# GpSimd makes the low half of the down weights in two instructions of 512 columns instead of one of 1024

## The chip, the core and the metric

The program runs on one core of one Trainium2 chip. The metric is the device time of one execution in microseconds (us); of a kernel that is run several times the median counts. Each engine of the core works through its own list of instructions in order: TensorE (PE in the rows; PEld is its loading of weights), VectorE (DVE), ScalarE (ACT), GpSimd (POOL) and SyncE (SP, which here only issues transfers). They wait for one another by semaphores.

## The reference

One layer on 2 x 1024 tokens of width 512, in float32. The tokens are normalised, and an attention (with an index that keeps 128 keys per query) and a mixture of eight experts both work on the normalised tokens; both results are added to the input. The change lies in the experts:

```python
def _L0_ffn_ref(x, gate_w, w1, w2, w3):
    router_probs = jax.nn.softmax(x_flat @ gate_w, axis=-1)
    topk_w, topk_idx = jax.lax.top_k(router_probs, TOP_K)      # 2 of 8
    ...
    h = jax.lax.ragged_dot(x_rep_sort, w1, group_sizes)        # 512 -> 1792
    h = jax.nn.silu(h) * jax.lax.ragged_dot(x_rep_sort, w3, group_sizes)
    out_sort = jax.lax.ragged_dot(h, w2, group_sizes)          # 1792 -> 512
```

## The kernel before

Each product in float32 is made from three matmuls (`three`, L551 to L553): every operand is split into a high part of reduced precision and a low part, the rest, and high x high, high x low and low x high are added up. So each weight that comes in must be split before TensorE can use it: ScalarE copies the high part, and another engine subtracts it from the weight to get the low part.

The expert stage is the last third of the program (from about 2218 us). The tokens are sorted by expert into 27 blocks: 12 big ones of two row tiles of 128 tokens and 15 small ones of one. Big and small take turns, and three small ones follow at the end, so that the last four blocks are all small. A block goes through its expert's inner width of 1792 in seven chunks of 256 columns. One row tile in one chunk is a unit: a chunk of a big block has two units, one of a small block has one.

For each chunk SP loads 1.5 MB of weights into one of four slots of `we` (L600): 2048 columns of up weights and 1024 of down weights. The slot is free again when the low halves of the chunk four before are made. Then

- ScalarE copies the high halves: `wgu_hi`, two instructions of 1024 columns (L1006, `up_hi`), and `wdn_hi`, one of 1024 (L1014, `down_hi`);
- VectorE subtracts for the up weights: `wgu_lo`, two instructions of 1024 (L1210, `up_lo`), one for each half, with a signal after each;
- GpSimd subtracts for the down weights: `wdn_lo`, one instruction of 1024 (L1714, `down_lo`). It is the only thing that GpSimd does in this stage.

Both subtractions read two operands from SBUF, the weight and its high half.

The order on each engine is written out by `moe_step(k, n)`, once per unit n. TensorE: the up products of unit n + 2 (12 matmuls in two halves, each of which waits for its `wgu_lo`), the transposes of unit n + 1 (L1977), the down products of unit n (6 matmuls, which wait for `wdn_lo` of the chunk); in one or two units of a block also the turning of a row tile of the next block (L1955). VectorE: `hf` of unit n + 1 (L1500), `hT_lo` of unit n (L1504), in some units the low part of a turned row tile `xeT` (L1493) or the block's output `ye` (L1511), and when a chunk closes the two `wgu_lo` of the chunk two units ahead of the next. `hf`, `hT_lo`, `xeT_lo` and `ye` read one operand from PSUM. ScalarE: the gate of unit n + 1 (`sg`, L992), `hT_hi` of unit n (L998), `wgu_hi`, and then `wdn_hi` of the chunk that takes the slot of the one just used. There are four slots of `wdn`, so the down weights are made three chunks ahead of their use.

Of the kernel before, what the change touches and what calls it, by code (L numbers as in the profile page):

```python
# [9 lines left out]
ALU = mybir.AluOpType  # L10
# [5 lines left out]
B, S, D = 2, 1024, 512  # L16
# [24 lines left out]
NRING = 4  # L41
NDOWN = 4
UP_HALF = KD * MC
# [162 lines left out]
def build(nc, io):  # L206
# [6 lines left out]
    with ctx:  # L213
        evs = {"act": [], "dve": [], "pool": [], "pe": [], "sp": []}

        def ev(name, owner, credit=0, step=1):
            e = Ev(ctx.enter_context(nc.semaphore(name)), credit, step)
            evs[owner].append(e)
            return e
# [8 lines left out]
        def place(name, shape, dt=F32):  # L228
            t = nc.alloc_sbuf_tensor_at(name, shape, dt, offset=cursor[0])
            cursor[0] += (int(np.prod(shape[1:])) * 4 + 31) // 32 * 32  # L230
            return t

        def pair(name, shape):

            return place(name + "_hi", shape, F32R), place(name + "_lo", shape, F32R)
# [137 lines left out]
        we = place("we", [P, NRING, 2 * KD * MC + 2 * D])  # L373
# [4 lines left out]
        wdn = pair("wdn", [P, NDOWN, 2 * D])  # L378
# [133 lines left out]
        wdnlo_ok = ev("wdnlo_ok", "pool", NRING)  # L512
# [58 lines left out]
        def plain(part):  # L571
            return part.bitcast(F32)
# [974 lines left out]
        def _(pool):  # L1547
# [163 lines left out]
            def down_lo(k, chunk):  # L1711
                slot = chunk % NDOWN
                pool.wait_ge(wdnhi_ok.sem, wdnhi_ok.at(chunk + k * NDOWN))
                pool.tensor_tensor(wdn[1][:, slot, :], we[:, chunk % NRING, 2 * UP_HALF:], plain(wdn[0][:, slot, :]), ALU.subtract).then_inc(wdnlo_ok.sem, wdnlo_ok.step)  # L1714

            with pool.Fori(0, NBLK * KC // NDOWN) as k:
                for chunk in range(NDOWN):
                    down_lo(k, chunk)
            for chunk in range(NBLK * KC // NDOWN * NDOWN, NBLK * KC):
                down_lo(0, chunk)  # L1720
# [361 lines left out]
```

## Time and profile before

| | us |
|---|---|
| median of three runs | 3562.39 (3562.1 to 3566.07) |
| profiled execution, device time | 3560.91 |
| its span, first to last instruction | 3558.7 |
| TensorE busy | 3047.4 (86% of the span) |
| L1714 on GpSimd, 189 instructions, busy | 495.5 (mean 2.622) |
| L1210 on VectorE, 378 instructions, busy | 644.5 (mean 1.745) |

The profiled execution is 1.5 us below the median. Busy times alone don't tell which engine sets the time, since the stages have different limits: the windows of single blocks and the chain of waits do. A duration in the trace runs from an instruction's start to its end and holds what it waits for in between, so that the same form can have very different durations. VectorE's rows overlap by some 0.08 us from one to the next. In a window's row stand its length and then the busy time, with the number of instructions, of PE, PEld, DVE, ACT and POOL, the granted TensorE clock as a share of 2.4 GHz, the busy share of the DMA engines and GB/s.

### The profile page before, as it was taken

What the parts mean: (1) busy time and instruction counts of PE and PEld (TensorE: products, weight loads), DVE (VectorE), ACT (ScalarE), POOL (GpSimd) and SP (SyncE); (2) the same over time, 40 slices, a digit from 0 to 9 for tenths busy, and PEclk for the clock granted to TensorE, in tenths of its full rate; (3) what the DMA queues carried; (4) which work ended last, traced back from release to release, by engine and by line L of the source; (5) the groups of instructions that cost most, each with busy time, mean ns of one, the idle gap of its engine ahead of it and who ended that gap; (6) DMA issues with size and microseconds to landing.
All of it is one profiled execution on the core that took longest, in us unless ns stands there. A gap on an engine that the chain in (4) does not pass through costs nothing.

```text
span 3558.7 us, 51738 instructions
## 1 busy us (share of the span) xinstructions
PE 3047.4 (86%) x15012; PEld 2518.4 (71%) x15012; DVE 2490.3 (70%) x4135; ACT 1678.6 (47%) x3046; POOL 1361.6 (38%) x996
## 2 busy tenths in 40 slices
PE   5677446766999999899999988999999999999993
PEld 4565435555888887778888876777777777777762
DVE  4799989997888788346555532665666666666696
ACT  3344223333555555235555542555555555555562
POOL 4454233442443434333333332433334333333355
PEclk9899668878999999999999998999999999999997
DMA  5200120002111111520100025666666666666686
GB/s 203 88 15 22 35 84 9 11 11 95 45 52 47 52 45 57 199 71 25 33 24 28 24 74 214 250 238 219 245 235 251 240 252 231 235 243 244 239 315 248
DMA packets 100386, 467.24 MB, mean 131 GB/s; under 512 B 11280, under 2 KB 18448, under 8 KB 73872
## 3 DMA queue, kind: packets, MB, share of 16 engines
q1 hardware_dynamic: 86480, 423.45, 32.9%
q0 software_dynamic: 6848, 29.36, 2.2%
q10 hardware_dynamic: 6912, 12.59, 1.0%
q8 instruction: 79, 1.29, 0.2%
q14 instruction: 67, 0.55, 0.0%
HBM read 394.58 MB, written 70.78 MB: 131 GB/s over the span
## 4 chain that ended last, share of the span: by engine, by line
PE 51%; DVE 27%; issue 14%; ACT 2%; DMA 2%; POOL 2%; DVEq 1%; SPq 0%; POOLq 0%; ACTq 0%
PE banks L551 16%; PE banks L553 16%; PE banks L552 15%; DVE wgu_lo L1210 7%; DVE acc L1321 6%; DVE m L1179 2%; PE banks L1886 2%; DVE acc L1187 2%; DVE PT_lo L1420 1%; PE banks L1977 1%; DVE turned L1309 1%; DVE probs L1403 1%; DVE hf L1500 1%; DVE scaled L1307 1%; DVE hT_lo L1504 1%
## 5 line engine op out<-in xcount | busy, mean ns | idle before, releaser
L1714 POOL TENSOR_TENSOR wdn_lo<-we,wdn_hi 128x1024 fp32r<-128x1024 f32 x189 | 495.5, 2622 | 810.5 <-ACT wdn_hi L1014 810.5
L1210 DVE TENSOR_TENSOR wgu_lo<-we,wgu_hi 128x1024 fp32r<-128x1024 f32 x378 | 644.5, 1745 | 46.2 <-ACT wgu_hi L1006 35.5
L1657 POOL TENSOR_SCALAR probs<-probs,rinv 128x128 f32<-128x128 f32 (+6 forms) x224 | 349.7, 1568 | 693.5 <-DVE rinv L1409 693.5
L1006 ACT ACTIVATE wgu_hi<-we 128x1024 fp32r<-128x1024 f32 x374 | 374.6, 1056 | 0.0
L992 ACT ACTIVATE sg<-banks 128x256 f32<-128x256 f32 x273 | 105.1, 385 | 532.2 <-PE banks L553 532.2
L1500 DVE TENSOR_TENSOR hf<-banks,sg 128x256 f32<-128x256 f32 x273 | 114.2, 418 | 311.5 <-ACT sg L992 295.6
L551 PE MATMUL banks<-wgu_hi,xeT_even_hi 128*128 128x512 f32 x728 | 291.9, 401 | 34.9 <-issue 15.0
L1403 DVE CUSTOM_DVE_ANT_0 probs<-banks,acc 128x128 f32<-128x128 f32 (+7 forms) x256 | 192.1, 751 | 175.5 <-PE banks L553 175.2
L1321 DVE SCALAR_TENSOR_TENSOR acc<-relu,iw,acc 128x256 f32<-128x256 f32 (+6 forms) x224 | 297.8, 1385 | 9.1 <-ACT relu L850 7.1
L553 PE MATMUL banks<-wgu_hi,xeT_even_lo 128*128 128x512 f32 x728 | 288.2, 396 | 0.0
L552 PE MATMUL banks<-wgu_lo,xeT_even_hi 128*128 128x512 f32 x728 | 287.4, 395 | 0.0
L919 ACT ACTIVATE PT_hi<-banks 128x512 fp32r<-128x512 f32 (+3 forms) x384 | 187.6, 489 | 205.3 <-PE banks L1886 204.5
L551 PE MATMUL banks<-ikT_hi,iqT_hi 128*128 128x512 f32 (+3 forms) x352 | 139.5, 396 | 135.7 <-ACT relu L850 134.3
L1420 DVE TENSOR_TENSOR PT_lo<-banks,PT_hi 128x512 fp32r<-128x512 f32 (+3 forms) x384 | 208.1, 550 | 67.2 <-ACT PT_hi L919 66.5
L551 PE MATMUL banks<-wdn_hi,hT_hi 128*128 128x512 f32 x546 | 236.9, 434 | 0.0
L877 ACT ACTIVATE probs<-probs,nmax 128x128 f32<-128x128 f32 (+7 forms) x256 | 198.1, 774 | 66.7 <-DVE nmax L1403 66.6
L553 PE MATMUL banks<-wdn_hi,hT_lo 128*128 128x512 f32 x546 | 215.6, 395 | 0.0
L552 PE MATMUL banks<-wdn_lo,hT_hi 128*128 128x512 f32 x546 | 214.2, 392 | 0.0
L1014 ACT ACTIVATE wdn_hi<-we 128x1024 fp32r<-128x1024 f32 x189 | 199.1, 1054 | 10.4 <-PE banks L553 10.4
L1615 POOL TENSOR_TENSOR iy<-scaled,turned 128x512 f32<-128x512 f32 x64 | 105.9, 1654 | 254.5 <-DVE turned L1309 254.5
L1886 PE MATMUL banks<-ident,probs 128*128 128x128 f32 x1152 | 192.3, 276 | 9.5 <-ACT probs L889 5.4
L551 PEld LDWEIGHTS banks<-wgu_hi,xeT_even_hi 128*128 128x128 f32 x728 | 139.3, 191 | 75.6 <-issue 30.7
(287 smaller groups left out, 8464.2 us busy)
## 6 DMA issues: line engine op xcount, KB each, us to landing
we<-in_we SPq DMA_DIRECT2D x189, 1536.0 KB, 7.4
oT_d<-oT SPq DMA_DIRECT2D x64, 256.0 KB, 2.1
oT_raw<-oT_d SPq DMA_DIRECT2D x32, 512.0 KB, 3.3
wh_raw<-in_wh SPq DMA_DIRECT2D x32, 320.0 KB, 2.9
xs_d<-zero SPq DMA_DIRECT2D x13, 768.0 KB, 9.5
ys_d<-ye SPq DMA_DIRECT2D x39, 256.0 KB, 5.0
ow_raw<-in_ow SPq DMA_DIRECT2D x32, 256.0 KB, 3.5
xe_even<-xs_d SPq DMA_DIRECT2D x26, 256.0 KB, 6.0
```

The lines of the kernel that those rows point to most:

```text
L551: pe.matmul(out, left[0], right[0], start=start, stop=False, skip_group_check=True)
L552: pe.matmul(out, left[0], right[1], start=False, stop=False, skip_group_check=True)
L553: return pe.matmul(out, left[1], right[0], start=False, stop=stop, skip_group_check=True)
L1006: act.activation(wgu[0][:, chunk % 2, half, :], we[:, r, half * UP_HALF:half * UP_HALF + UP_HALF], ACT.Copy).then_inc(wguhi_ok.sem, wguhi_ ...
L1014: act.activation(wdn[0][:, chunk % NDOWN, :], we[:, r, 2 * UP_HALF:], ACT.Copy).then_inc(wdnhi_ok.sem, wdnhi_ok.step)
L1210: dve.tensor_tensor(wgu[1][:, q, half, :], we[:, r, half * UP_HALF:half * UP_HALF + UP_HALF], plain(wgu[0][:, q, half, :]), ALU.subtract). ...
L1321: dve.scalar_tensor_tensor(a, relu[:, r, 0:EXT[i]], iw[:, i, bass.ds(h, 1)], a, ALU.mult, ALU.add).then_inc(acc_ok.sem, acc_ok.step)
L1403: dve.tensor_tensor_reduce(probs[:, OFF[i]:OFF[i + 1]], scores_psum(i % 2, EXT[i]), acc[:, OFF[i]:OFF[i + 1]], -SCALE, 3.0e38, ALU.add, AL ...
L1420: dve.tensor_tensor(PT[1][:, jj % 3, lo:512], banks[:, shared_bank(u, o), lo:512], plain(PT[0][:, jj % 3, lo:512]), ALU.subtract).then_inc ...
L1657: pool.tensor_scalar(a, a, rinv[:, i:i + 1], None, ALU.mult).then_inc(p_norm.sem, p_norm.step)
L1714: pool.tensor_tensor(wdn[1][:, slot, :], we[:, chunk % NRING, 2 * UP_HALF:], plain(wdn[0][:, slot, :]), ALU.subtract).then_inc(wdnlo_ok.se ...
L1886: last = pe.transpose(out[:, (i - 4 * s) * P:(i - 4 * s + 1) * P], probs[:, OFF[i] + kt * P:OFF[i] + kt * P + P], ident[:])
```

## The change

The subtraction for the down weights is cut into two instructions of 512 columns that follow each other on GpSimd. The first waits for `wdn_hi` as before; only the second signals that the low half is there. What is computed stays the same, and so does the order of all other instructions.

```diff
             def down_lo(k, chunk):
                 slot = chunk % NDOWN
                 pool.wait_ge(wdnhi_ok.sem, wdnhi_ok.at(chunk + k * NDOWN))
-                pool.tensor_tensor(wdn[1][:, slot, :], we[:, chunk % NRING, 2 * UP_HALF:], plain(wdn[0][:, slot, :]), ALU.subtract).then_inc(wdnlo_ok.sem, wdnlo_ok.step)
+                pool.tensor_tensor(wdn[1][:, slot, 0:D], we[:, chunk % NRING, 2 * UP_HALF:2 * UP_HALF + D], plain(wdn[0][:, slot, 0:D]), ALU.subtract)
+                pool.tensor_tensor(wdn[1][:, slot, D:], we[:, chunk % NRING, 2 * UP_HALF + D:], plain(wdn[0][:, slot, D:]), ALU.subtract).then_inc(wdnlo_ok.sem, wdnlo_ok.step)
```

## Rows read from the trace of the kernel before

**Rows 1.** Windows: a small block, a big one, the last small ones.

```profile
2288.60:2314.70 26.10, 23.98 (x111) 18.54 (x110) 26.10 (x23) 19.33 (x28) 13.85 (x6) 1.00 0.85 319
2323.00:2384.00 61.00, 61.00 (x284) 49.97 (x283) 33.03 (x47) 31.52 (x53) 18.95 (x7) 1.00 0.57 210
3371.00:3488.00 117.00, 107.11 (x474) 81.21 (x473) 117.00 (x99) 82.89 (x119) 59.99 (x23) 1.00 0.85 310
```

**Rows 2.** Chain of waits in a small block: start, us, engine, line.

```profile
2684.60 0.41 DVE hf L1500
...
2710.86 0.50 PE banks L551
```

**Rows 3.** Timeline of VectorE and GpSimd in a big block: start, us, idle before.

```profile
2661.13 0.42 DVE L1500 TENSOR_TENSOR hf<-banks,sg 128x256 f32<-128x256 f32 x1 [0.73 <-ACT sg L992]
...
2665.46 0.42 DVE L1500 TENSOR_TENSOR hf<-banks,sg 128x256 f32<-128x256 f32 x1 [3.58 <-ACT sg L992]
...
2666.71 2.36 DVE L1210 TENSOR_TENSOR wgu_lo<-we,wgu_hi 128x1024 fp32r<-128x1024 f32 x2 [0.49 <-ACT wgu_hi L1006]
...
2668.65 2.67 POOL L1714 TENSOR_TENSOR wdn_lo<-we,wdn_hi 128x1024 fp32r<-128x1024 f32 x1 [5.99 <-ACT wdn_hi L1014]
```

**Rows 4.** Timeline of VectorE in a small block: pairs one, two, five.

```profile
2685.26 4.57 DVE L1210 TENSOR_TENSOR wgu_lo<-we,wgu_hi 128x1024 fp32r<-128x1024 f32 x2
...
2690.42 4.47 DVE L1210 TENSOR_TENSOR wgu_lo<-we,wgu_hi 128x1024 fp32r<-128x1024 f32 x2
...
2695.48 0.68 DVE L1493 TENSOR_TENSOR xeT_even_lo<-banks,xeT_even_hi 128x512 fp32r<-128x512 f32 x1
...
2706.24 4.56 DVE L1210 TENSOR_TENSOR wgu_lo<-we,wgu_hi 128x1024 fp32r<-128x1024 f32 x2
```

**Rows 5.** Timeline, the fifth pair: VectorE's two instructions apart, and GpSimd's.

```profile
2706.24 1.21 DVE L1210 TENSOR_TENSOR wgu_lo<-we,wgu_hi 128x1024 fp32r<-128x1024 f32 x1
...
2707.38 3.43 DVE L1210 TENSOR_TENSOR wgu_lo<-we,wgu_hi 128x1024 fp32r<-128x1024 f32 x1
...
2706.53 3.19 POOL L1714 TENSOR_TENSOR wdn_lo<-we,wdn_hi 128x1024 fp32r<-128x1024 f32 x1 [3.69 <-ACT wdn_hi L1014]
```

**Rows 6.** Timeline, the fourth pair: VectorE's first instruction, and GpSimd's.

```profile
2700.95 2.97 DVE L1210 TENSOR_TENSOR wgu_lo<-we,wgu_hi 128x1024 fp32r<-128x1024 f32 x1
...
2700.45 2.40 POOL L1714 TENSOR_TENSOR wdn_lo<-we,wdn_hi 128x1024 fp32r<-128x1024 f32 x1 [2.30 <-ACT wdn_hi L1014]
```

**Rows 7.** Two lines of GpSimd, 1024 and 512 columns: ns shortest/median/longest.

```profile
L1714 POOL TENSOR_TENSOR wdn_lo<-we,wdn_hi x189: 2338/2672/3410, 2218.3 to 3493.1; 128x1024 fp32r<-128x1024 f32 x189
...
L1703 POOL TENSOR_TENSOR ow_lo<-ow_raw,ow_hi x32: 1262/1805/2257, 1432.7 to 2187.7; 128x512 fp32r<-128x512 f32 x32
```

**Rows 8.** Timeline of the index stage: two GpSimd instructions in a row, VectorE waiting.

```profile
245.26 1.32 POOL L1559 TENSOR_TENSOR wi_lo<-wi_raw,wi_hi 128x384 fp32r<-128x384 f32 x1
246.54 1.75 POOL L1620 TENSOR_TENSOR iqT_lo<-iy,iqT_hi 128x512 fp32r<-128x512 f32 x1
...
245.64 1.49 DVE L1321 SCALAR_TENSOR_TENSOR acc<-relu,iw,acc 128x512 f32<-128x512 f32 x1
```

**Rows 9.** Timeline of TensorE in the same small block, around its first wait.

```profile
2689.26 0.39 PE L553 MATMUL banks<-wgu_hi,xeT_odd_lo 128*128 128x512 f32 x1
2689.88 0.50 PE L551 MATMUL banks<-wgu_hi,xeT_odd_hi 128*128 128x512 f32 x1 [0.24 <-DVE wgu_lo L1210]
...
2691.59 0.60 PE L1955 MATMUL banks<-ident,xe_even 128*128 128x128 f32 x4
2691.95 0.48 PE L551 MATMUL banks<-wdn_hi,hT_hi 128*128 128x512 f32 x1
```

**Rows 10.** Timeline of VectorE: first and last pair of the last four blocks.

```profile
3371.04 4.55 DVE L1210 TENSOR_TENSOR wgu_lo<-we,wgu_hi 128x1024 fp32r<-128x1024 f32 x2
...
3493.20 4.49 DVE L1210 TENSOR_TENSOR wgu_lo<-we,wgu_hi 128x1024 fp32r<-128x1024 f32 x2
```

**Rows 11.** Waits of TensorE's weight loads, 2684 to 2720: us, times, longest.

```profile
PEld banks L551 <- DVE wgu_lo L1210: 3.8, 4, 1.3
```

## Prediction, made before the changed kernel ran

> **What bounds the kernel now.** I read the page first: TensorE is busy for most of the span, so the question is where it is not. The windows of the expert stage answer that. In a big block TensorE is busy in all of the window and VectorE in about half of it; in a small block, and in the four small blocks at the end, VectorE is busy without a gap and TensorE is not [rows 1]. The chain of waits says the same: in a small block it runs on VectorE from 2684.6 to 2710.8 and passes to TensorE only at 2710.86 [rows 2]. So TensorE bounds the big blocks, VectorE the small ones, and a change on GpSimd can matter only through VectorE.
>
> It does. In a big block the two L1210 instructions of a chunk (wgu_lo, 1024 columns each) take 2.36 us together, because GpSimd's L1714 starts when they are almost done. There `hf` rows that follow each other are 4.33 us apart: TensorE's pace for one unit [rows 3]. In a small block the same pair takes 4.57 and 4.56 us [rows 4]. Two placings show why. When VectorE is first, its first L1210 takes 1.21 us and the second 3.43; GpSimd's instruction began during the first and ends 0.9 us before the second [rows 5]. When GpSimd is first, VectorE's first takes 2.97 us and ends 1.07 after GpSimd [rows 6]. Instructions of these two engines that read two SBUF operands do not run beside each other here: one waits until the other is through. From here on I call what they take in turns the port.
>
> **The change, part by part.** One GpSimd instruction of 1024 columns becomes two of 512 with nothing between them; only the second signals.
>
> *GpSimd's own time.* An undisturbed 1024 takes 2.338 us, an undisturbed 512 (same operation and types, L1703) 1.262 [rows 7]. Two cost 2.524, so 0.19 us more per chunk. In big blocks that is hidden: GpSimd idles 6 us before its instruction [rows 3], the weights made are for three chunks ahead, and the load that waits for them (SP's L600, chunk n+4) is wanted long after. There I cost it at nothing; without that cover it would be 0.19 a chunk.
>
> *How long each holds the port.* A full 1024 lengthens VectorE's pair from 2.36 to 4.57, so it holds the port for 2.21. 512 columns fewer are 2.338 - 1.262 = 1.08 less, so a half holds it for 1.13. The ends: half of 2.21 = 1.11, and the whole undisturbed instruction, 1.26. I take 1.13, from the difference of two rows of the same operation.
>
> The Trainium skill (SBUF — State Buffer, section "SBUF: two separate sides") says that a GpSimd instruction takes a port pair shared with VectorE for all of the instruction. Taken to the letter a half would hold it for its full 1.26 us and the sum below would be 3525; the rows speak for a little less, since a 1024 would then hold 2.34 where the pair grows by 2.21.
>
> *Who gets the port at the new seam.* No row of this kernel shows two L1714 back to back with VectorE waiting, but the index stage has the same meeting: wi_lo (GpSimd, 245.26) is followed at 246.54 by iqT_lo with no gap, and VectorE's acc, begun at 245.64, is waiting. wi_lo ends at 246.58, acc at 247.13, and iqT_lo takes 1.75 us where 1.26 is its undisturbed time [rows 8, 7]: at the seam the waiting VectorE instruction went first, and GpSimd's next one waited for it. I take it that the order in a small block becomes first L1210, first half (A), second L1210, second half (B).
>
> *A chunk in a small block.* B now runs while VectorE does hf and hT_lo, which do not wait for the port. They last 0.67 us (a pair ends at 2685.26 + 4.57 = 2689.83, less the overlap of 0.08, and the next begins at 2690.42 [rows 4]), so 0.46 us of B is left when VectorE asks for the next L1210. GpSimd works in order, so the next A cannot pass B; VectorE has then been waiting and goes first again. The order keeps itself, and the chunk is the port's round: 2 x 1.14 + 2 x 1.13 = 4.55 us (1.14: half of 2.36 with the overlap out). Where VectorE also does xeT_lo (0.68 [rows 4]) or ye, B is covered in full and some 0.05 us is added. GpSimd's A must be ready before the first L1210 ends; ACT's wdn_hi releases L1714 today 0.29 us after that L1210's start [rows 5] or 0.50 before it [rows 6], so it is.
>
> *A small block between big ones.* Five pairs lie on the chain, from 2685.26 to the end of the fifth at 2706.24 + 4.56 = 2710.80: 25.54 us [rows 4]. After: 4 x 4.55 + 2 x 0.05 (two chunks turn a row tile) + the last pair (2.36 + 1.13) = 21.8, so VectorE is 3.75 us earlier. TensorE cannot use all of it. Its first wait ended at 2689.88; the matmul before began at 2689.26 and the pace is 0.23, so without that wait it had gone on at 2689.49 [rows 9]. Its last ended at 2710.86, four units later [rows 2]. Four units at 4.33 and two turnings of a row tile at 0.4 (0.36 from 2691.59 to 2691.95 [rows 9]) end at 2707.6. So 3.2 us is saved and TensorE is the next bound. Eleven such blocks: 35.2 us.
>
> *The last four small blocks* run as one: 25 pairs, the first at 3371.04, the last from 3493.20 to 3497.69 [rows 10], 126.65 us, 5.09 a chunk. After: 24 x 4.55 + 6 x 0.05 (six chunks hold xeT_lo or ye) + 3.49 = 113.0, 13.7 us less. TensorE's pace of 4.33 plus a seventh of 0.4, 4.39, lies below 4.55, so here the port stays the bound.
>
> *The sum.* 35.2 + 13.7 = 48.9 us. The profiled execution took 3560.91 (span 3558.7), the median of three is 3562.39, 1.5 above; I take the saving off the median: **3513 us**. With a hold of 1.26 the round is 4.80, a small block saves 2.7 and the end 7.8: 37.5 in all, 3525. With 1.11 it is 3512. If the end too ran at TensorE's pace, 4.39 a chunk, it would be 4 us less again, 3509.
>
> **The rivals.**
>
> *1. The port is not handed over at the seam (slower).* In the index stage GpSimd's second instruction had a semaphore to look at; A and B have none between them. If GpSimd asks for the port again before VectorE is let in, the two halves act as one instruction that is 0.19 us longer. Each of the 11 x 5 + 25 = 80 pairs on the chain then pays it, nothing hides it there, and the time is 3562 + 15 = 3577. It decides as soon as VectorE's second L1210 still takes 3.4 us or more. For it: the missing wait. Against it: short GpSimd instructions in a row each cost their start anew (two 512 cost 0.19 more than one 1024), and in that start the port can change hands.
>
> The Trainium skill (GPSIMD Engine Reference, section 2.1 Instruction dispatch) speaks for this rival: GpSimd's cores go on to the next instruction each by itself, with no barrier between instructions. No run here shows it yet.
>
> *2. GpSimd is first in many chunks.* With A, first L1210, B, second L1210, the pair ends as late as today. Of the five pairs in a small block two have VectorE first today (4.57 and 4.56). If only these two gain, 0.4 x 48.9 = 20, 3543. Against it is the argument above, that B holds GpSimd back.
>
> *3. The loads bound the end.* Each chunk's load waits for B, 1.13 us after the second L1210, where the second L1210 ends last today. At 5.09 a chunk the DMA engines are busy for 0.85 [rows 1], so they need 4.33 us a chunk, under 4.55. If latency made them late and the end stayed as it is: 3562 - 35 = 3527.
>
> *4. Nothing measurable.* VectorE is earlier but ACT or TensorE turns out to be as late: 3556 to 3569. Against it: TensorE's waits in a small block are for wgu_lo, 3.8 us [rows 11].
>
> **How the numbers follow.** Forecast (3500 to 3525) 0.64, rival 3 0.08, rival 2 0.08, rival 4 0.09, rival 1 0.11. Faster by over 0.2% (about 7 us, what a measurement here can tell from no change): 0.64 + 0.08 + 0.08 = 0.80; within it 0.09; slower 0.11. The range goes from 3500, a little under the 3509 without waits, to 3552, past rival 2; rivals 1 and 4 are left out, 0.20.
>
> **What would show it.** In the changed profile: GpSimd's expert instruction twice 189 times with 512 columns, 1.26 undisturbed; in small blocks VectorE's second L1210 near 2.3 us instead of 3.43, and the first near 1.7 (its rest of B); steps from pair to pair near 4.55 in the end, small blocks about 3 us shorter, big blocks unchanged; TensorE's waits for wgu_lo in small blocks nearly gone. A second L1210 of 3.5 us or more, or a pair still at 4.5, proves the seam wrong; pairs that shorten with TensorE still waiting would prove the chain wrong.

## The result, and the profile after

The changed kernel takes 3504.22 us (median of four runs, 3501.02 to 3507.83), the kernel before 3562.24 in its own four (3558.58 to 3566.07). The ratio is 0.9837, with a 95% interval from 0.982 to 0.9854: 58 us less by the medians. By the spans of the two profiled executions it is 3558.7 - 3504.2 = 54.5 us, and these are the microseconds that the traces can place (the profiled execution of before lies 1.3 us under its median, that of the changed kernel, 3506.65, 2.4 over). 3513 was predicted.

The page of the changed kernel first: busy time of each engine, the chain that ended last, and three of the costliest groups (in a group: busy time, mean ns of one, idle time before it).

```profile
PE 3032.3 (87%) x15012; PEld 2525.1 (72%) x15012; DVE 2425.7 (69%) x4135; ACT 1678.5 (48%) x3046; POOL 1510.3 (43%) x1185
...
PE 60%; DVE 21%; issue 11%; ACT 2%; POOL 2%; DMA 2%; DVEq 1%; SPq 0%; POOLq 0%; ACTq 0%
...
L1210 DVE TENSOR_TENSOR wgu_lo<-we,wgu_hi 128x1024 fp32r<-128x1024 f32 x378 | 579.5, 1573 | 45.9 <-ACT wgu_hi L1006 35.4
L1714 POOL TENSOR_TENSOR wdn_lo<-we,wdn_hi 128x512 fp32r<-128x512 f32 x189 | 312.4, 1653 | 609.2 <-ACT wdn_hi L1014 608.9
...
L1715 POOL TENSOR_TENSOR wdn_lo<-we,wdn_hi 128x512 fp32r<-128x512 f32 x189 | 341.7, 1808 | 0.0
```

GpSimd's part is now L1714 and L1715, 654 us in place of 495.5: by the prediction's 0.19 us for a second start some 36 us of the growth are starts (189 x 0.19), the rest is waits inside the instructions. VectorE's L1210 is 65 us shorter in sum (644.5 before). TensorE is not busier than it was; it stands less.

The windows that answer to [rows 1], of a small block, a big one and most of the end:

```profile
2668.80:2691.00 22.20, 22.20 (x108) 18.37 (x107) 22.20 (x23) 18.38 (x28) 18.86 (x10) 1.00 0.89 335
2700.00:2760.00 60.00, 60.00 (x281) 49.25 (x280) 31.10 (x46) 30.67 (x52) 20.88 (x14) 1.00 0.60 216
3327.00:3435.00 108.00, 105.53 (x481) 82.91 (x480) 108.00 (x102) 83.94 (x120) 95.08 (x47) 1.00 0.90 337
```

In the small block TensorE is now busy without a gap, as it always was in the big one; VectorE too, but it is no longer what TensorE waits for. At the end VectorE still has no gap and TensorE stands 2.5 of 108 us. The chain of waits in the same small block, which ran on VectorE in [rows 2], holds TensorE's lines alone:

```profile
by line: PE banks L553 31.5%; PE banks L551 30.4%; PE banks L552 30.3%; PE banks L1978 4.6%; PE banks L1956 3.6%
```

The timeline shows how it comes about: VectorE's first two chunks of that block, and GpSimd's (start, length, both us). They answer to [rows 5].

```profile
2668.83 1.22 DVE L1210 TENSOR_TENSOR wgu_lo<-we,wgu_hi 128x1024 fp32r<-128x1024 f32 x1
2669.96 2.32 DVE L1210 TENSOR_TENSOR wgu_lo<-we,wgu_hi 128x1024 fp32r<-128x1024 f32 x1
...
2672.86 1.65 DVE L1210 TENSOR_TENSOR wgu_lo<-we,wgu_hi 128x1024 fp32r<-128x1024 f32 x1
2674.44 2.31 DVE L1210 TENSOR_TENSOR wgu_lo<-we,wgu_hi 128x1024 fp32r<-128x1024 f32 x1
```

```profile
2669.55 1.64 POOL L1714 TENSOR_TENSOR wdn_lo<-we,wdn_hi 128x512 fp32r<-128x512 f32 x1 [5.85 <-ACT wdn_hi L1014]
2671.15 2.29 POOL L1715 TENSOR_TENSOR wdn_lo<-we,wdn_hi 128x512 fp32r<-128x512 f32 x1
2673.86 1.80 POOL L1714 TENSOR_TENSOR wdn_lo<-we,wdn_hi 128x512 fp32r<-128x512 f32 x1 [0.42 <-ACT wdn_hi L1014]
2675.62 2.29 POOL L1715 TENSOR_TENSOR wdn_lo<-we,wdn_hi 128x512 fp32r<-128x512 f32 x1
```

The second L1210, 3.43 us before, now lasts 2.32: it waits for one half instead of a whole instruction. L1715, the second half, starts at 2671.15 and takes 2.29 us instead of 1.26, since it lets that second L1210 through first and then runs beside `hf` and `hT_lo`. So the order is first L1210, first half, second L1210, second half. Over all of the stage but its ends no L1210 is longer than 2.33 us, in the view of one line (shortest, median, longest ns), where the same view of before has 3440 as its longest:

```profile
L1210 DVE TENSOR_TENSOR wgu_lo<-we,wgu_hi x354: 1206/1226/2326, 2281.4 to 3427.3; 128x1024 fp32r<-128x1024 f32 x177
```

TensorE's weight loads waited for `wgu_lo` 45.9 us, 49 times, between 2280 and 3500 in the trace of before; now, between 2280 and 3450, the waits are these (us, times, longest). In the small block around 2667 to 2703 there is none; all twelve lie in the end.

```profile
PEld banks L551 <- issue: 19.7, 7, 4.8
...
PEld banks L551 <- DVE wgu_lo L1210: 5.3, 12, 1.0
```

**Where the 54.5 us are.** I cut the expert stage into blocks, each from the first `hT_lo` of a block to that of the next. Seven small blocks between big ones went from 34.4-34.7 to 31.1-31.3 us each, 23.3 in sum. The other four lie where the program's loop of six blocks ends, and can be measured only with the big block behind them: 412.0 to 395.7 us for the four pairs, 16.3 less. The last four blocks went from 131.26 to 119.19, 12.1 less. The first block gave 1.5, and four of the other seven big ones 0.15 each, 0.6 in sum; the last three did not change. Together 53.8 us; the other 0.7 lies ahead of the first block and behind the last.

### The profile page after: what moved, and what is told of

Read it like the earlier page. It is cut to its first block, busy times and chain, and to the rows that moved or that the text cites. A ratio compares the mean times of both kernels' runs of the same rounds, so it can differ in the third digit from the quotient of the medians.

```text
span 3504.2 us, 51927 instructions
## 1 busy us (share of the span) xinstructions
PE 3032.3 (87%) x15012; PEld 2525.1 (72%) x15012; DVE 2425.7 (69%) x4135; ACT 1678.5 (48%) x3046; POOL 1510.3 (43%) x1185
## 3 DMA queue, kind: packets, MB, share of 16 engines
q1 hardware_dynamic: 86480, 423.45, 33.4%
## 4 chain that ended last, share of the span: by engine, by line
PE 60%; DVE 21%; issue 11%; ACT 2%; POOL 2%; DMA 2%; DVEq 1%; SPq 0%; POOLq 0%; ACTq 0%
PE banks L551 19%; PE banks L553 18%; PE banks L552 18%; DVE acc L1321 6%; DVE wgu_lo L1210 2%; DVE m L1179 2%; PE banks L1887 2%; DVE acc L1187 2%; PE banks L1978 2%; DVE PT_lo L1420 1%; DVE turned L1309 1%; DVE probs L1403 1%; DVE scaled L1307 1%; POOL ow_lo L1703 1%; DVE turned L1308 1%
## 5 line engine op out<-in xcount | busy, mean ns | idle before, releaser
L1210 DVE TENSOR_TENSOR wgu_lo<-we,wgu_hi 128x1024 fp32r<-128x1024 f32 x378 | 579.5, 1573 | 45.9 <-ACT wgu_hi L1006 35.4
L1714 POOL TENSOR_TENSOR wdn_lo<-we,wdn_hi 128x512 fp32r<-128x512 f32 x189 | 312.4, 1653 | 609.2 <-ACT wdn_hi L1014 608.9
L1715 POOL TENSOR_TENSOR wdn_lo<-we,wdn_hi 128x512 fp32r<-128x512 f32 x189 | 341.7, 1808 | 0.0
L551 PE MATMUL banks<-wgu_hi,xeT_even_hi 128*128 128x512 f32 x728 | 290.0, 398 | 17.4 <-issue 15.8
```

The costliest lines, as they stand in the source:

```text
L551: pe.matmul(out, left[0], right[0], start=start, stop=False, skip_group_check=True)
L1210: dve.tensor_tensor(wgu[1][:, q, half, :], we[:, r, half * UP_HALF:half * UP_HALF + UP_HALF], plain(wgu[0][:, q, half, :]), ALU.subtract). ...
L1714: pool.tensor_tensor(wdn[1][:, slot, 0:D], we[:, chunk % NRING, 2 * UP_HALF:2 * UP_HALF + D], plain(wdn[0][:, slot, 0:D]), ALU.subtract)
L1715: pool.tensor_tensor(wdn[1][:, slot, D:], we[:, chunk % NRING, 2 * UP_HALF + D:], plain(wdn[0][:, slot, D:]), ALU.subtract).then_inc(wdnlo ...
```

## The experiments

The theory is the prediction's: what counts is the stretch for which GpSimd keeps VectorE from the port in one piece, and the port changes hands at the seam. The rivals are the handover that fails without a semaphore, a gain that comes from elsewhere (shorter work on VectorE, another order), and the question of what bounds the kernel after. All times are medians; "small" is a small block between big ones, "end" the last four blocks in the profiled execution, "a chunk" the mean step from pair to pair there. The kernel before took 3561.17 us beside the first four runs and 3558.91 beside the last four.

| kernel | us | ratio, 95% interval | small | end | a chunk |
|---|---|---|---|---|---|
| before | 3562.24 | | 34.6 | 131.26 | 5.09 |
| changed | 3504.22 | 0.9837 (0.982 to 0.9854) | 31.3 | 119.19 | 4.62 |
| e1, VectorE cut instead | 3568.11 | 1.0018 (1.0009 to 1.0028) | 35.1 | 133.25 | 5.17 |
| e2, four of 256 | 3500.13 | 0.9837 (0.982 to 0.9853) | 31.3 | 119.55 | 4.68 |
| e3, 8 columns only | 3491.25 | 0.9801 (0.9784 to 0.9817) | 31.3 | 113.66 | 4.34 |
| e4, halves at the end only | 3548.49 | 0.9961 (0.9949 to 0.9974) | 34.65 | 119.23 | 4.62 |
| e5, halves once more | 3503.97 | 0.984 (0.9823 to 0.9857) | 31.3 | 119.14 | 4.62 |
| e6, 768 and 256 | 3539.1 | 0.9942 (0.9925 to 0.996) | 33.4 | 126.86 | 4.93 |
| e7, 256 and 768 | 3494.54 | 0.9816 (0.98 to 0.9832) | 31.3 | 114.72 | 4.44 |
| e8, a wait between halves | 3503.13 | 0.9836 (0.9819 to 0.9853) | 31.3 | 119.23 | 4.62 |

### e1: VectorE's subtraction cut instead

```diff
-                    dve.tensor_tensor(wgu[1][:, q, half, :], we[:, r, half * UP_HALF:half * UP_HALF + UP_HALF],
-                                      plain(wgu[0][:, q, half, :]), ALU.subtract).then_inc(wgulo_ok.sem, wgulo_ok.step)
+                    for lo in range(0, UP_HALF, UP_HALF // 2):
+                        hi = lo + UP_HALF // 2
+                        last = dve.tensor_tensor(wgu[1][:, q, half, lo:hi], we[:, r, half * UP_HALF + lo:half * UP_HALF + hi],
+                                                 plain(wgu[0][:, q, half, lo:hi]), ALU.subtract)
+                    last.then_inc(wgulo_ok.sem, wgulo_ok.step)
```

> GpSimd's instruction is whole again (1024 columns); VectorE's two L1210 of a chunk are cut into four of 512 instead. Theory (the gain comes from VectorE being let in between GpSimd's halves, so that it waits for one hold of 1.1 us inside a pair and not for 2.2): a pair in a small block still grows by some 2.2 us and costs two more starts, 0.05 to 0.1 us; small blocks 34.6 us or more, total 3562 to 3575. Rival (any finer cutting lets the two engines interleave better): pairs near 3.5, small blocks near 31.5, total 3505 to 3520.

Slightly slower than before, 1.0018. The timeline of a small block (VectorE's four instructions, and GpSimd's one beside them):

```profile
2686.98 4.69 DVE L1212 TENSOR_TENSOR wgu_lo<-we,wgu_hi 128x512 fp32r<-128x512 f32 x4
```

```profile
2687.70 2.82 POOL L1717 TENSOR_TENSOR wdn_lo<-we,wdn_hi 128x1024 fp32r<-128x1024 f32 x1 [5.84 <-ACT wdn_hi L1014]
```

VectorE's chunk is 4.69 us where it was 4.57 [rows 4]. More seams on VectorE's side change nothing that it waits for; two more instructions only cost 0.12. The gain belongs to the seam on GpSimd.

### e2: four pieces of 256

```diff
-                pool.tensor_tensor(wdn[1][:, slot, :], we[:, chunk % NRING, 2 * UP_HALF:], plain(wdn[0][:, slot, :]), ALU.subtract).then_inc(wdnlo_ok.sem, wdnlo_ok.step)
+                cuts = (0, 256, 512, 768, 1024)
+                for lo, hi in zip(cuts, cuts[1:]):
+                    last = pool.tensor_tensor(wdn[1][:, slot, lo:hi], we[:, chunk % NRING, 2 * UP_HALF + lo:2 * UP_HALF + hi], plain(wdn[0][:, slot, lo:hi]), ALU.subtract)
+                last.then_inc(wdnlo_ok.sem, wdnlo_ok.step)
```

> GpSimd's 1024 columns in four instructions of 256. Theory (in the last four blocks the two engines share one port and its round is the bound, two L1210 and all of GpSimd's columns): no shorter than with halves, and GpSimd pays two more starts of 0.19 us; a chunk at the end takes 4.6 to 4.9 us, a small block between big ones 31.3 as with halves, total 3505 to 3515. Rival (VectorE's wait shrinks with the piece, so the end falls to TensorE's pace): 4.39 a chunk at the end, total 3497 or less.

3500.13 us, a little under what was expected; the small blocks are as with halves, and the end takes 4.68 a chunk, as the theory said. VectorE's pairs are shorter still (2.9 to 3.5 us), but that no longer helps. GpSimd's window in the end, of the halves and then of the quarters (length, busy, instructions):

```profile
3352.00:3417.00 65.00, 58.48 (x29) 1.00 0.93 348
```

```profile
3352.00:3417.00 65.00, 65.00 (x55) 1.00 0.93 344
```

GpSimd has no gap left: with two starts more in each chunk than the halves have (an undisturbed piece of 256 takes 0.72 us, four take 2.88 where two halves take 2.52) it is itself the bound. The chain of waits between 3365 and 3376 lies on it, and ScalarE waits for the loads, which wait for GpSimd to free a slot: each is issued 0.2 us after the last piece of a chunk ends (us, times, longest, between 3352 and 3417):

```profile
by line: POOL wdn_lo L1716 84.9%; issue 29.4%; POOLq L1719 0.4%
```

```profile
ACT wgu_hi L1006 <- DMA we<-in_we: 15.1, 13, 2.2
```

VectorE in turn waits for ScalarE, as its timeline shows:

```profile
3370.80 3.22 DVE L1210 TENSOR_TENSOR wgu_lo<-we,wgu_hi 128x1024 fp32r<-128x1024 f32 x2 [1.55 <-ACT wgu_hi L1006]
```

### e3: GpSimd's part nearly taken away

```diff
-                pool.tensor_tensor(wdn[1][:, slot, :], we[:, chunk % NRING, 2 * UP_HALF:], plain(wdn[0][:, slot, :]), ALU.subtract).then_inc(wdnlo_ok.sem, wdnlo_ok.step)
+                pool.tensor_tensor(wdn[1][:, slot, 0:8], we[:, chunk % NRING, 2 * UP_HALF:2 * UP_HALF + 8], plain(wdn[0][:, slot, 0:8]), ALU.subtract).then_inc(wdnlo_ok.sem, wdnlo_ok.step)
```

> GpSimd subtracts only the first 8 of the 1024 columns of the down weights' low half (the others are zero), so it hardly uses the port; all signals stay. This leaves out part of the computation. Theory (the port is all that lengthens VectorE's pairs): pairs 2.4 us everywhere, small blocks between big ones 30.9 to 31.3, since with halves they are at TensorE's pace already, the end at 4.39 a chunk, total 3494 to 3500. Rival (in small blocks something else, ScalarE's copies or the loads, also holds VectorE): pairs over 2.6 or VectorE idle there, small blocks stay above 32.

The rest of the edit, left out above, sets the low halves to zero once, ahead of the stage. 3491.25 us, 70 below the kernel before, of which the halves bring 58. It shows what is left when nothing waits for GpSimd's subtraction; it is no exact least time, as the profiled span of e7 is shorter still (3489.6 us against 3494.6). None of VectorE's subtractions (L1211 here, L1210 in the other kernels) waits for GpSimd any more, and TensorE has no gap in the end (the window of the changed kernel has 105.53 of 108):

```profile
L1211 DVE TENSOR_TENSOR wgu_lo<-we,wgu_hi x361: 1211/1221/1228, 2279.4 to 3429.1; 128x1024 fp32r<-128x1024 f32 x181
```

```profile
3327.00:3435.00 108.00, 108.00 (x505) 88.81 (x504) 79.24 (x105) 86.14 (x124) 11.80 (x24) 1.00 0.84 332
```

Two things follow. A small block takes 31.3 us here too, so with halves it is already at TensorE's pace and there is nothing more to gain in it. A block of the end takes 30.77 us here and, from the second on, 32.77 with halves: there the port is still the bound.

### e4: halves in the last 25 chunks only

```diff
+                parts = 2 if halves else 1
+                for j in range(parts):
+                    lo, hi = j * 2 * D // parts, (j + 1) * 2 * D // parts
...
-            with pool.Fori(0, NBLK * KC // NDOWN) as k:
+            with pool.Fori(0, 41) as k:
                 for chunk in range(NDOWN):
-                    down_lo(k, chunk)
-            for chunk in range(NBLK * KC // NDOWN * NDOWN, NBLK * KC):
-                down_lo(0, chunk)
+                    down_lo(k, chunk, False)
+            for chunk in range(164, NBLK * KC):
+                down_lo(0, chunk, True)
```

> Whole instructions up to chunk 163, halves only for chunks 164 to 188, the last four blocks. Theory (what is gained in a small block stays gained, block by block): only the end becomes shorter, by 12 us as with halves everywhere, small blocks between big ones 34.6 as before, total 3548 to 3552. Rival (the halves gain in the loop and the end only follows): 3558 to 3562.

3548.49 us, 12.7 below the kernel before. The end takes 119.23 us, as in the changed kernel, and a small block 34.65, as before, with the long pair still in it:

```profile
2689.96 4.57 DVE L1210 TENSOR_TENSOR wgu_lo<-we,wgu_hi 128x1024 fp32r<-128x1024 f32 x2
```

So the terms of the sum add up from separate places: about 12 us at the end, and the rest ahead of it, for the most part in the small blocks between big ones.

### e5: the changed kernel once more

> The changed kernel itself, beside the next three on the same chip: 3500 to 3508, small blocks between big ones 31.3, 4.62 a chunk at the end, and four loop ends of the expert stage with TensorE standing 4 to 5 us at each (22.0 us in all before, 17.4 with halves in the first trace). If that difference was chance, this run shows 20 to 25.

3503.97 us, ratio 0.984; 31.3 us in a small block and 4.62 a chunk again. TensorE's stands at the loop ends add up to 18.6 us (they are counted under "What was not in the sum" below): less than the 20 to 25 that would have made the first difference chance, but not by much.

### e6 and e7: unequal pieces, the large one first or the small one

```diff
+                cuts = (0, 768, 1024)
```

> GpSimd's 1024 columns as 768 and then 256. Theory (a pair waits for the first piece alone, and what is left of the second after hf and hT_lo delays the next pair): the first piece holds the port for 1.67 us inside the pair, so pairs near 4.0; the second, 0.57, is covered by hf and hT_lo. A chunk 4.6, with xeT_lo or ye 5.2; small blocks between big ones 32.5 to 33.2, the end 4.75 a chunk, total 3526 to 3538. Rival (any seam gives the same gain): small blocks 31.3, total 3500 to 3508.

```diff
+                cuts = (0, 256, 1024)
```

> GpSimd's 1024 columns as 256 and then 768. Theory: the first piece holds the port for 0.57 us inside the pair, so pairs of 2.9 and of 2.9 plus the rest of the second piece, 1.0 us, that delays the next first L1210; the port's round is unchanged, 4.5 a chunk at the end, small blocks between big ones at TensorE's pace, 31.3, total 3498 to 3508. Rival (the gain follows the first piece's length, each quarter as much): small blocks and end shorter than with halves by as much as 768 first is longer, total 3480 or less.

The rest of both edits is the loop of e2. These two are the test of the prediction's mechanism, since they do the same work in the same number of instructions. With 768 first 3539.1 us, just above the interval I had given; with 256 first 3494.54, under it. With 768 first VectorE's second L1210 waits for the longer piece, up to 2.89 us in all, and the piece left behind is short and ends early, so that GpSimd can be first in the next chunk. The timeline of VectorE in e6's end: a chunk of the normal kind, then one in which GpSimd began 0.03 us before VectorE and both its pieces lie inside the pair, then the one behind it:

```profile
3356.41 4.00 DVE L1210 TENSOR_TENSOR wgu_lo<-we,wgu_hi 128x1024 fp32r<-128x1024 f32 x2
...
3366.20 4.57 DVE L1210 TENSOR_TENSOR wgu_lo<-we,wgu_hi 128x1024 fp32r<-128x1024 f32 x2
...
3371.36 4.22 DVE L1210 TENSOR_TENSOR wgu_lo<-we,wgu_hi 128x1024 fp32r<-128x1024 f32 x2
```

With 256 first the long piece comes behind the second L1210, beside `hf`, `hT_lo` and, where there is one, `ye` or `xeT_lo`. VectorE in e7's end, pairs of two chunks without an extra instruction and of one with it ahead, and then the window of all engines there:

```profile
3352.72 3.89 DVE L1210 TENSOR_TENSOR wgu_lo<-we,wgu_hi 128x1024 fp32r<-128x1024 f32 x2
...
3357.20 0.67 DVE L1493 TENSOR_TENSOR xeT_odd_lo<-banks,xeT_odd_hi 128x512 fp32r<-128x512 f32 x1
3357.80 3.30 DVE L1210 TENSOR_TENSOR wgu_lo<-we,wgu_hi 128x1024 fp32r<-128x1024 f32 x2
...
3361.68 3.89 DVE L1210 TENSOR_TENSOR wgu_lo<-we,wgu_hi 128x1024 fp32r<-128x1024 f32 x2
```

```profile
3352.00:3417.00 65.00, 65.00 (x303) 52.49 (x302) 65.00 (x64) 52.28 (x76) 64.74 (x30) 1.00 0.97 363
```

The chunk with `xeT_lo` ahead has a pair that is 0.59 us shorter, so the two steps from 3352.72 to 3361.68 last 8.96 us, twice 4.48: the extra instruction is hidden in full. There is no long pair. From the second block of the end on a block takes 31.36 us, 4.48 a chunk (4.44 in the table is the mean over all 24 steps, with a first one of 3.48), and TensorE, VectorE and GpSimd are all busy to within 0.3 of 65 us. This kernel is faster than the halves too: 9.4 us under the halves by the medians. By the spans it is 12.7 (3502.3 for e5, 3489.6 for e7), of which 4.4 lie in the end and 8.0 at the four loop ends. The first part is what the mechanism explains; for the second see below, its cause is open.

### e8: a semaphore wait between the halves

```diff
+                pool.tensor_tensor(wdn[1][:, slot, 0:D], we[:, chunk % NRING, 2 * UP_HALF:2 * UP_HALF + D], plain(wdn[0][:, slot, 0:D]), ALU.subtract).then_inc(wdnhalf_ok.sem, wdnhalf_ok.step)
+                pool.wait_ge(wdnhalf_ok.sem, wdnhalf_ok.at(chunk + k * NDOWN))
+                pool.tensor_tensor(wdn[1][:, slot, D:], we[:, chunk % NRING, 2 * UP_HALF + D:], plain(wdn[0][:, slot, D:]), ALU.subtract).then_inc(wdnlo_ok.sem, wdnlo_ok.step)
```

> The halves with a semaphore between them: the second waits until the first has signalled. Theory (without a wait the port already changes hands between the halves): the same order of first L1210, A, second L1210, B, at most 0.1 us a chunk more on GpSimd, total 3500 to 3510. Rival (without the wait GpSimd now and then takes the port twice in a row): fewer long pairs, the end under 4.55 a chunk, total 3496 or less.

No difference: 3503.13 us against 3503.97, 31.3 in a small block, 4.62 a chunk. GpSimd's two halves in a small block, and all L1211 (L1210 of the other kernels):

```profile
2669.06 1.65 POOL L1715 TENSOR_TENSOR wdn_lo<-we,wdn_hi 128x512 fp32r<-128x512 f32 x1 [5.73 <-ACT wdn_hi L1015]
2670.78 2.16 POOL L1717 TENSOR_TENSOR wdn_lo<-we,wdn_hi 128x512 fp32r<-128x512 f32 x1
...
L1211 DVE TENSOR_TENSOR wgu_lo<-we,wgu_hi x356: 1205/1225/2324, 2281.1 to 3429.7; 128x1024 fp32r<-128x1024 f32 x178
```

The wait opens a gap of 0.07 us before the second half, which then takes 0.13 less. The longest L1211 is 2324 ns, as without a wait (2326). The port is handed over whether or not GpSimd has something to look at. The three long pairs that are described below are there with the wait as well (4.54 us at 3357.45), so a missing wait is not what makes them.

## Why the prediction was right, and where it was not

**What bounds the kernel: held.** VectorE bounded the small blocks by way of the port, and TensorE the big ones, which hardly changed (61.25 to 61.1 us).

**The seam: held.** The order is first L1210, first half, second L1210, second half. The second L1210 takes 2.31 to 2.32 us and the first 1.65 (2.3 and 1.7 were given). Rival 1 is out: no second L1210 comes near 3.4, and e8 takes away what spoke for it, the missing wait. The Trainium skill (GPSIMD Engine Reference, section 2.1 Instruction dispatch) says that GpSimd's cores pass from one instruction to the next with no barrier. Whether they do so here no run shows; VectorE gets in between all the same, with and without a wait.

**How long a half holds the port: right in kind, 3% too long.** 1.13 us was taken. The clean steps of the end, such as 3341.00 to 3345.47 or 3373.76 to 3378.24, are 4.48 us: less 2 x 1.14 for VectorE that leaves 2 x 1.10. The lower bound, 1.11, was the better value. The Trainium skill (SBUF — State Buffer, section "SBUF: two separate sides") says that the port pair is taken for all of an instruction. To the letter that would be the undisturbed 1.26 us; the steps show 1.10, and the measurement decides.

**A small block between big ones: held.** 3.3 us against the 3.2 worked out from TensorE's pace; e3, in which VectorE waits for nothing on GpSimd, has the same 31.3, which shows that TensorE is the next bound. Eleven of them make 36.6, if the four at the loop ends, which can't be measured alone, save as much as the seven others; 35.2 was forecast.

**"The order keeps itself", and with it "B is covered in full and some 0.05 us is added": this step failed in the end.** It holds with `hf` and `hT_lo` alone between two pairs. The 0.05 is too small by the prediction's own rows: 0.67 us of `hf` and `hT_lo` and 0.60 of `xeT_lo` are 0.14 more than the 1.13 that B takes. With `ye` ahead of them, the second half is through before VectorE asks, and if the next chunk's `wdn_hi` is ready GpSimd goes first. VectorE and then GpSimd at such a place in the changed kernel:

```profile
3354.44 3.90 DVE L1210 TENSOR_TENSOR wgu_lo<-we,wgu_hi 128x1024 fp32r<-128x1024 f32 x2
3358.26 0.68 DVE L1511 COPY ye<-banks 128x512 f32<-128x512 f32 x1
...
3359.52 4.54 DVE L1210 TENSOR_TENSOR wgu_lo<-we,wgu_hi 128x1024 fp32r<-128x1024 f32 x2
```

```profile
3357.21 2.28 POOL L1715 TENSOR_TENSOR wdn_lo<-we,wdn_hi 128x512 fp32r<-128x512 f32 x1
3359.46 1.28 POOL L1714 TENSOR_TENSOR wdn_lo<-we,wdn_hi 128x512 fp32r<-128x512 f32 x1
3360.71 2.28 POOL L1715 TENSOR_TENSOR wdn_lo<-we,wdn_hi 128x512 fp32r<-128x512 f32 x1
```

The second half ends at 3359.49, the next first half starts at 3359.46 and VectorE asks at 3359.52, 0.06 us too late. Both halves then lie inside the pair, 4.54 us, as a whole instruction did. The same comes back at 3392.29 and 3425.05. The prediction had named a pair still at 4.5 as a proof that the seam is wrong. These three are none: each of their L1210 lasts 2.30 to 2.32 us, so VectorE waits twice for one half and never for both in a row.

The four steps around each of the first two (5.08, 5.13, 5.06, 4.04) take 19.31 us where four clean ones take 17.92: 1.4 a block more, where the prediction had 0.1. One of these steps holds an `xeT_lo`; around the third, where none follows, the four steps (5.09, 5.12, 4.48, 4.03) are 0.8 longer than clean ones. The shorter hold gives back 7 x 0.07 = 0.5 a block. So the end is 4.62 a chunk and not 4.55, and saved 12.1 us instead of 13.7. e7 shows the cause from the other side: with a long second piece there is no such pair, and a chunk takes 4.48 from the second block on.

In the small blocks between big ones it does no harm, since the pair after `ye` finds GpSimd idle for 5.85 us, waiting for `wdn_hi`. Nor is it B that keeps the order where `xeT_lo` stands ahead of the pair. In the small block shown above B ends at 2677.91 and VectorE asks at 2677.93, so GpSimd would be first here too; it comes second only because ScalarE's `wdn_hi` is 0.88 us late:

```profile
2678.79 1.50 POOL L1714 TENSOR_TENSOR wdn_lo<-we,wdn_hi 128x512 fp32r<-128x512 f32 x1 [0.88 <-ACT wdn_hi L1014]
```

That the order held at these steps was luck, by the reason that the prediction gave for it.

**What was not in the sum.** At the four loop ends TensorE stands with no wait that the profile shows, 4.5 to 6.0 us before and 3.7 to 4.4 after. The row of the first matmul after the first of these stands, in the kernel before and in the changed one (idle time before it at the end):

```profile
2422.05 0.79 PE L551 MATMUL banks<-wgu_hi,xeT_even_hi 128*128 128x512 f32 x1 [4.50 <-issue]
```

```profile
2411.90 0.79 PE L551 MATMUL banks<-wgu_hi,xeT_even_hi 128*128 128x512 f32 x1 [4.08 <-issue]
```

From the start of the last matmul ahead of a stand to the start of the first one behind it, the stands add up to 22.0 us before and 17.4 after (16.7 to 18.6 in e2, e5 and e8, 21.3 in e6, 24.6 and 24.7 in e1 and e4, 12.6 in e7). By the spans 54.5 us were saved and 48.9 forecast: the small blocks brought 1.4 more than their term, the loop ends 3.0 that had no term (16.3 less four times 3.3), the first block and the big ones 2.1, what lies ahead of and behind the blocks 0.7, and the end 1.6 less. So the errors of the two terms cancel, which is luck, and what had no term moved the result below the forecast. The other 3.5 us between 3513 and 3504 are the distance of the two profiled executions from their medians.

Why the stands become shorter is not shown. The traces tell what comes just ahead of their end: in both kernels TensorE begins again 1.6 to 2.4 us after a 16 KB packet of the DMA queue that brings instructions has ended, at all four loop ends; for which engine, the profile does not tell. These packets are not faster in the changed kernel (0.9 to 1.9 us each before, 1.0 to 2.1 after). They start sooner: 1.9 to 2.4 us into the stand before, between 0.8 us ahead of it and 1.1 us into it after, and between 0.8 ahead and 0.3 into it in e7. Nor does the load of the DMA engines alone settle it: it is about 0.9 in the stands of the changed kernel and 0.3 to 0.5 in those of e3, which still add up to 15.7 us. What makes the packet start sooner stays open.

**The other rivals.** Rival 2 (GpSimd first in many chunks) happens three times in the end here, and often in e6, at 3539, near the 3543 given for it. Rival 3 did not come: the loads follow at 4.48 a chunk in e7 with the DMA engines 0.97 busy. Rival 4 is out by 58 us.

## What to carry to other kernels

Where a VectorE instruction that reads two SBUF operands is much longer than when nothing runs beside it (here 3.43 us against 1.21), look for a GpSimd instruction that reads two SBUF operands at the same time, and cut that one: what VectorE waited for here was one piece, and the rest fell into VectorE's work on PSUM. Choose the cut by what follows: the piece behind VectorE's last such instruction should not be through before the longest work that can stand there. Here that is 1.27 us; a half, 1.10, fell short of it, and 768 columns, which held VectorE for some 1.67 in e6 (2.88 less 1.21), did not. (256 and 768 columns took 3494.5 us, two halves 3504, 768 and 256 took 3539; of the first difference only 4.4 us are shown to come from this.) And make no more pieces than GpSimd has time for. Where a forecast says that an order keeps itself, work out its margin at every kind of step, the rare ones too: here 0.06 us decided it three times.

## What the runs showed of the hardware that was not expected

- GpSimd's hold on VectorE is shorter than its instruction: 1.10 us of an undisturbed 1.26 at 512 columns, 2.21 of 2.34 at 1024.
- A VectorE instruction that waits went ahead of GpSimd's next one at every seam in the traces of the two kernels with halves, also with nothing between the two (longest L1210 2326 ns without a wait, 2324 with one).
- Cutting on VectorE's side bought nothing here and cost 0.06 us for each instruction more (4.69 against 4.57 us for two more).
- After the first loop end of the changed kernel TensorE's granted clock is 0.50, 1.2 GHz, as the window shows (length, busy PE, PEld, DVE, ACT, POOL, clock, DMA share, GB/s); TensorE had stood for 4.08 us before. It then worked without a gap, and in the window from 2418 the clock was 1.00, 2.4 GHz, again. The other three loop ends, and the four of the kernel before, show the same fall; after the second one of e7, with a stand of 1.8 us, the clock stayed at 1.00. So a loop end costs more than its stand: the four pairs above took 395.7 us, where four pairs of the others (31.3 and 61.1) take 369.6; the stands are 17.4 of the 26.1 us more:

```profile
2411.90:2414.90 3.00, 3.00 (x7) 2.43 (x8) 0.00 (x0) 0.00 (x0) 0.47 (x1) 0.50 0.43 167
2418.00:2422.00 4.00, 4.00 (x21) 3.28 (x20) 0.75 (x3) 0.29 (x2) 0.00 (x0) 1.00 0.66 224
```
